# Layernorm of the next block interleaved with the residual row tiles, and its transposes with the output matmuls

### Which function is being tuned?

```python
def _layernorm(x, axis=-1, eps=1e-05):
    m = jnp.mean(x, axis=axis, keepdims=True)
    v = jnp.var(x, axis=axis, keepdims=True)
    return (x - m) / jnp.sqrt(v + eps)

x = x + attention(_layernorm(x), wq, wk, wv, wo)             # rotary, causal, 32 heads
x = x + low_rank_feed_forward(_layernorm(x), U1, V1, U2, V2, b1, b2)
x = x + latent_attention(_layernorm(x), ...)
x = x + low_rank_feed_forward(_layernorm(x), U1, V1, U2, V2, b1, b2)
x = x + selective_scan(_layernorm(x), ...)
x = x + (_layernorm(x) @ nf4_weights.T + bias)
x = x + grouped_query_attention(_layernorm(x), Wq, Wkv, Wo, bo)
x = x + (_layernorm(x) @ nf4_weights.T + bias)
```

### What was edited?

`ln_vector`, `ln_tensor` and their calls between blocks are split by tile. `residual_vector` follows each residual add with that tile's statistics and with the normalising of the tile in front. The output matmuls of each block are followed, from the second tile on, by the transposes of the tile in front. The feed-forward's outputs go to banks 0 and 1 instead of 6 and 7. The waits for `lap` stand before the last tile's normalising and copy, and before the next block's work.

```diff
+def ln_stats(dve, m, s, i, t):
+    n = NT * i + t
+    if i > 0:
+        dve.wait_ge(s.x_updated, NT * (i - 1) + t + 1)
+    dve.bn_stats(m.stats[:, t, :], m.x[:, t, :]).then_inc(s.ln_stats, 1)
+    dve.wait_ge(s.ln_stats, n + 1)
+    dve.bn_aggr(m.mv[:, t, :], m.stats[:, t, :]).then_inc(s.ln_aggr, 1)
+
+def ln_norm(dve, m, s, i, t):
+    n = NT * i + t
+    dve.wait_ge(s.ln_rstd, n + 1)
+    if n >= 2:
+        dve.wait_ge(s.ln_turned, n - 1)
+    dve.tensor_scalar(m.xn[:, t % 2, :], m.x[:, t, :], m.mv[:, t, 0:1], m.rstd[:, t:t + 1],
+                      ALU.subtract, ALU.mult).then_inc(s.ln_xn, 1)
+
+def ln_turn(pe, m, s, i, t):
+    n = NT * i + t
+    pe.wait_ge(s.ln_xn, n + 1)
+    if n >= 2:
+        pe.wait_ge(s.ln_copied, n - 1)
+    for c in range(NC):
+        mm = pe.transpose(m.bank[:, 6 + t % 2, c * P:(c + 1) * P],
+                          m.xn[:, t % 2, c * P:(c + 1) * P], m.ident[:, :])
+    mm.then_inc(s.ln_turned, 1)
...
-def residual_vector(dve, m, s, i, made, bank, k=None):
+def residual_vector(dve, m, s, i, made, bank, k=None, normed=True, lap=0):
     for t in range(NT):
         dve.wait_ge(made, t + 1)
...
         dve.tensor_tensor(m.x[:, t, :], m.x[:, t, :], m.bank[:, bank(t), :],
                           ALU.add).then_inc(s.x_updated, 1)
+        if normed:
+            ln_stats(dve, m, s, i + 1, t)
+            if t >= 1:
+                ln_norm(dve, m, s, i + 1, t - 1)
+    if lap:
+        dve.wait_ge(s.lap, lap)
+    if normed:
+        ln_norm(dve, m, s, i + 1, NT - 1)
...
     (output_tensor)
         mm.then_inc(a.out_made, 1)
+        if t == 1:
+            pe.wait_ge(a.out_copied, NT)
+        if t >= 1:
+            ln_turn(pe, m, s, a.i + 1, t - 1)
+    ln_turn(pe, m, s, a.i + 1, NT - 1)
...
     (feed_tensor)
-        pe.matmul(m.bank[:, 6 + t % 2, :], m.zT[:, t * P:(t + 1) * P], m.V2[:, :],
+        pe.matmul(m.bank[:, t % 2, :], m.zT[:, t * P:(t + 1) * P], m.V2[:, :],
                   start=True, stop=True).then_inc(f.out_made, 1)
+        if t >= 1:
+            ln_turn(pe, m, s, f.i + 1, t - 1)
+    ln_turn(pe, m, s, f.i + 1, NT - 1)
...
     (scan_tensor; latent_output_tensor and nf4_tensor likewise)
         mm.then_inc(s.scan_out_made, 1)
+        if t >= 1:
+            ln_turn(pe, m, s, LN_S + 1, t - 1)
+    ln_turn(pe, m, s, LN_S + 1, NT - 1)
```

More of the change, by code:

```diff
@@ L282, in __init__ @@
         self.rep_c = [sem(f"rep_c_{k}") for k in range(4)]
+def ln_stats(dve, m, s, i, t):
[12 more added lines that the diff above has]
+                      ALU.subtract, ALU.mult).then_inc(s.ln_xn, 1)
 def ln_vector(dve, m, s, i):
+    dve.wait_ge(s.x_loaded, 16)
     for t in range(NT):
[L290 to L303, removed]
+        ln_stats(dve, m, s, i, t)
+        if t >= 1:
+            ln_norm(dve, m, s, i, t - 1)
+    ln_norm(dve, m, s, i, NT - 1)
 def ln_gpsimd(pool, m, s, i):
@@ L313, in ln_gpsimd, with ln_scalar @@
                            ALU.pow).then_inc(s.ln_rstd, 1)
+def ln_turn(pe, m, s, i, t):
[7 more added lines that the diff above has]
+    mm.then_inc(s.ln_turned, 1)
 def ln_tensor(pe, m, s, i):
     for t in range(NT):
[L318 to L328, removed]
+        ln_turn(pe, m, s, i, t)
+def ln_scalar(act, m, s, i, lap=0):
     for t in range(NT):
+        if lap and t == NT - 1:
+            act.wait_ge(s.lap, lap)
         act.wait_ge(s.ln_turned, NT * i + t + 1)
@@ L1091, in nf4_tensor @@
         mm.then_inc(made, 1)
+        if t >= 1 and i == LN_N1:
+            ln_turn(pe, m, s, i + 1, t - 1)
+    if i == LN_N1:
+        ln_turn(pe, m, s, i + 1, NT - 1)
 def kv_tensor(pe, m, s, wkv):
@@ L1616, in _ @@
                 add_bias_gpsimd(pool, m, s, LN_F1, 0, 0)
-                pool.wait_ge(s.lap, 1)
                 ln_gpsimd(pool, m, s, LN_M)
                 add_bias_gpsimd(pool, m, s, LN_M, 1, 1)
+                pool.wait_ge(s.lap, 1)
                 latent_gpsimd(pool, m, s, attM)
-                pool.wait_ge(s.lap, 2)
                 ln_gpsimd(pool, m, s, LN_F2)
@@ L1647, in _ @@
                 feed_scalar(act, m, s, ff1)
-                act.wait_ge(s.lap, 1)
-                ln_scalar(act, m, s, LN_M)
+                ln_scalar(act, m, s, LN_M, 1)
                 latent_scalar(act, m, s, attM)
@@ L1652, in _ @@
                 latent_output_scalar(act, m, attM)
-                act.wait_ge(s.lap, 2)
-                ln_scalar(act, m, s, LN_F2)
+                ln_scalar(act, m, s, LN_F2, 2)
                 feed_scalar(act, m, s, ff2)
@@ L1677, in _ @@
                 residual_vector(dve, m, s, LN_A, attA.out_made, lambda t: t % 2)
-                ln_vector(dve, m, s, LN_F1)
                 feed_vector(dve, m, s, ff1)
-                residual_vector(dve, m, s, LN_F1, ff1.out_made, lambda t: 6 + t % 2, 0)
-                dve.wait_ge(s.lap, 1)
-                ln_vector(dve, m, s, LN_M)
+                residual_vector(dve, m, s, LN_F1, ff1.out_made, lambda t: t % 2, 0, lap=1)
                 latent_vector(dve, m, s, attM)
                 attend_vector(dve, m, attM)
-                residual_vector(dve, m, s, LN_M, attM.out_made, lambda t: t % 2, 1)
-                dve.wait_ge(s.lap, 2)
-                ln_vector(dve, m, s, LN_F2)
+                residual_vector(dve, m, s, LN_M, attM.out_made, lambda t: t % 2, 1, lap=2)
                 feed_vector(dve, m, s, ff2)
-                residual_vector(dve, m, s, LN_F2, ff2.out_made, lambda t: 6 + t % 2, 2)
-                ln_vector(dve, m, s, LN_S)
+                residual_vector(dve, m, s, LN_F2, ff2.out_made, lambda t: t % 2, 2)
                 scan_vector(dve, m, s)
                 residual_vector(dve, m, s, LN_S, s.scan_out_made, lambda t: 2 + t)
-                ln_vector(dve, m, s, LN_N1)
                 residual_vector(dve, m, s, LN_N1, s.n1_made, lambda t: t, 3)
-                ln_vector(dve, m, s, LN_KV)
                 next_pass(dve, "dve")
@@ L1701, in _ @@
                 residual_vector(dve, m, s, LN_G, attG.out_made, lambda t: t % 2, 0)
-                ln_vector(dve, m, s, LN_N2)
-                residual_vector(dve, m, s, LN_N2, s.n2_made, lambda t: t, 1)
+                residual_vector(dve, m, s, LN_N2, s.n2_made, lambda t: t, 1, normed=False)
                 next_pass(dve, "dve")
@@ L1729, in _ @@
                 output_tensor(pe, m, s, attA, m.wA[:, 3], lambda pe: None)
-                ln_tensor(pe, m, s, LN_F1)
                 feed_tensor(pe, m, s, ff1)
                 pe.wait_ge(s.lap, 1)
-                ln_tensor(pe, m, s, LN_M)
                 latent_tensor(pe, m, s, attM)
@@ L1737, in _ @@
                 pe.wait_ge(s.lap, 2)
-                ln_tensor(pe, m, s, LN_F2)
                 feed_tensor(pe, m, s, ff2)
-                ln_tensor(pe, m, s, LN_S)
                 scan_tensor(pe, m, s)
-                ln_tensor(pe, m, s, LN_N1)
                 nf4_tensor(pe, m, s, LN_N1, s.n1_made)
-                ln_tensor(pe, m, s, LN_KV)
                 kv_tensor(pe, m, s, wgkv)
@@ L1752, in _ @@
                 output_tensor(pe, m, s, attG, wgo, lambda pe: None)
-                ln_tensor(pe, m, s, LN_N2)
                 nf4_tensor(pe, m, s, LN_N2, s.n2_made)
```

### What did one profiled run look like?

One profiled execution on the slowest core, in us unless ns is written; L12 is line 12 of the kernel. 1 busy time (PEld: TensorE's weight loads), 2 busy tenths in 40 slices (PEclk: granted clock), 3 DMA queues, 4 the chain that ended last, 5 costly groups with the idle time before them and its releaser, 6 DMA issues.

```text
span 4474.0 us, 43204 instructions
## 1 busy us (share of the span) xinstructions
PE 3426.2 (77%) x15732; PEld 1564.2 (35%) x15776; DVE 2707.5 (61%) x3893; ACT 1636.0 (37%) x2731; POOL 929.2 (21%) x752
## 2 busy tenths in 40 slices
PE   1897876678978766689787666897886668796978
PEld 0442332234423322344233223443332234343444
DVE  6636469935464699354646993546469936363544
ACT  0443433314434333144352331443523315352434
POOL 5000016610000166100001662000016620101010
PEclk6897989988979899889798998897989988887979
DMA  3010010020100100201001002010000020101010
GB/s 111 1 61 1 1 38 28 10 66 1 61 1 1 38 21 17 66 1 61 1 1 34 18 24 66 1 61 1 1 28 17 31 52 2 24 2 24 2 24 11
DMA packets 121580, 113.28 MB, mean 25 GB/s; under 512 B 80172, under 2 KB 85016, under 8 KB 121240
## 3 DMA queue, kind: packets, MB, share of 16 engines
q1 hardware_dynamic: 121368, 110.43, 7.9%
HBM read 98.88 MB, written 10.75 MB: 25 GB/s over the span
## 4 chain that ended last, share of the span: by engine, by line
PE 53%; DVE 34%; ACT 5%; issue 4%; DMA 2%; another core or an unknown queue 1%; SPq 1%; DVEq 0%; ACTq 0%
DVE banks L1318 13%; PE banks L465 6%; DVE arena L1325 6%; PE banks L509 6%; DVE row_max L557 5%; PE banks L492 4%; PE banks L1123 4%; PE banks L687 4%; PE banks L1045 3%; PE banks L323 3%; PE banks L1089 3%; PE banks L1174 2%; PE banks L867 2%; PE banks L668 2%; PE banks L1035 2%
## 5 line engine op out<-in xcount | busy, mean ns | idle before, releaser
L557 DVE TENSOR_REDUCE row_max<-banks 128x1 f32<-128x512 f32 (+3 forms) x1216 | 761.6, 658 | 252.6 <-PE banks L468 159.4
L622 ACT ACTIVATE arena<-banks 128x512 f32<-128x512 f32 (+1 forms) x1216 | 658.5, 578 | 569.6 <-PE banks L495 360.2
L1167 PE MATMUL banks<-arena,ident 128*128 128x512 f32 x1024 | 535.1, 650 | 349.5 <-DVE arena L1325 349.2
L1249 POOL TENSOR_TENSOR arena<-arena 128x1024 f32<-128x1024 f32 x256 | 604.9, 2363 | 522.5 <-DVE banks L1318 383.1
L1318 DVE TENSOR_TENSOR_SCAN banks<-banks,arena 128x1024 f32<-128x1024 f32 x256 | 588.1, 2297 | 36.4 <-ACT banks L1223 7.4
L310 POOL TENSOR_SCALAR ln_rstd<-ln_mean_var 128x1 f32<-128x1 f32 x144 | 33.0, 229 | 2731.7 <-DVE ln_mean_var L296 2731.7
L465 PE MATMUL banks<-arena 128*128 128x512 bf16 (+4 forms) x1500 | 523.6, 374 | 63.4 <-DVE row_max L557 32.1
L1223 ACT ACTIVATE banks<-arena,A 128x511 f32<-128x511 f32 x512 | 332.1, 681 | 567.7 <-DVE banks L1318 512.7
L492 PE MATMUL banks<-arena 128*128 128x512 bf16 (+4 forms) x1528 | 463.4, 333 | 18.6 <-ACT arena L622 12.3
L1167 PEld LDWEIGHTS banks<-arena,ident 128*128 128x128 f32 x1024 | 188.5, 201 | 689.1 <-DVE arena L1325 531.9
L323 PE MATMUL banks<-ident,xn 128*128 128x128 f32 x576 | 135.9, 420 | 303.4 <-DVE xn L302 266.3
(11 more groups left out here) (166 smaller groups left out, 4288.3 us busy)
## 6 DMA issues: line engine op xcount, KB each, us to landing
arena<-state_rows SPq DMA_DIRECT2D x64, 512.0 KB, 3.9
arena<-in_W_inT SPq DMA_DIRECT2D x8, 2048.0 KB, 11.7
arena<-in_W_outT SPq DMA_DIRECT2D x4, 2048.0 KB, 10.9
x_res<-in_x SPq DMA_DIRECT2D x4, 1024.0 KB, 5.4
arena<-in_wq SPq DMA_DIRECT2D x4, 1024.0 KB, 9.0
arena<-in_wk SPq DMA_DIRECT2D x4, 1024.0 KB, 10.4
arena<-in_wv SPq DMA_DIRECT2D x4, 1024.0 KB, 12.5
arena<-in_wo SPq DMA_DIRECT2D x4, 1024.0 KB, 14.5
```

What stands on the lines that cost most here:

```text
L557: dve.tensor_reduce(m.mx[:, hg % 2, v:v + tile.heads], m.bank[:, u % 2, tile.all()].rearrange("p (g n) -> p g n", g=tile.heads), AX.X, ALU ...
L622: act.activation(a.probs[:, i % SLOTS, tile.all()], m.bank[:, 2 + i % 3, tile.all()], ACT.Exp, scale=a.scale).then_inc(a.exped, 1)
L1167: mm = pe.matmul(m.bank[:, 6, :], m.ident[:, :], m.prod[:, u % 2, x, :], start=False, stop=(k == 3 and x == 1))
L1249: pool.tensor_tensor(m.drive[:, u % 2], m.xs[:, j, :].unsqueeze(1).to_broadcast([P, 2, S]), m.brep[:, 2 * k:2 * k + 2, :], ALU.mult).then_ ...
```

### How long did it take before?

| | |
|---|---|
| time, median of 3 runs | 4475.03 us (4471.91 to 4477.47) |
| profiled execution | 4475.97 us, span 4474.0 us |
| TensorE matmul busy | 3426.2 us (77%) |
| VectorE busy | 2707.5 us (61%) |
| ScalarE busy | 1636.0 us (37%) |
| GpSimd busy | 929.2 us (21%) |
| chain that ended last | PE 53%, DVE 34%, ACT 5%, issue 4% |
| mean granted TensorE clock | 0.882 of full speed |

### Did it help?

New time over old: 1.0211, so slower.

The changed kernel takes 4568.98 us (median of 4 runs, 4562.77 to 4572.97) against 4473.47 us for the kernel before, measured beside it: a ratio of 1.0211, with a 95% interval of 1.0193 to 1.0229. It is about 95 us slower. The direction was the one forecast; the time lies above the forecast range of 4512 to 4555 us.

The account below looks back on a forecast made before the run. At the 28 hand-overs the work runs alone in one line, so TensorE's waits move the end. +32 us at 16 and +26 us at 12 sum to +58 us, or 4533 us, between 4512 and 4555.

Parts of the forecast that it names:

- The direction: Whole kernel: slower, with chance 0.91, against 0.05 for faster and 0.04 for the same.
- The stops: At hand-overs between blocks, TensorE waits for VectorE after output matmuls 1, 2 and 3, 2.05 us each, 6.15 for three.
- the rival reading: Waits fit under the matmuls at the 16 long hand-overs, tail 6 us for 8, about 4440 us; faster had 0.05.
- The long hand-overs: 16 hand-overs after first attention, scan, NF4 and grouped attention: 10.1 us against 8.0, about +2.0 each, +32 us.
- The short hand-overs: 12 hand-overs after feed-forward and latent blocks: about 14.2 us against 11.6, taken as +2.2 each, +26 us.
- a tile's matmul: Output matmul of one tile at the 12 feed-forward and latent hand-overs: 0.87 us, two pieces of 13.90/32.
- the prediction's sum of 14.2: Feed-forward and latent hand-overs, first output matmul to next block: residual, VectorE tiles, normalising, transposes, matmul and wait, about 14.2 us.
- The clock as a mere widening: TensorE, idling in more places, may be granted a lower clock; this only widens the range upward, with no size given.

### Why the direction was right and the size too small

The kernel became 95 us slower because TensorE, whose instructions run in order, was made to wait three times in each of the 28 hand-overs for a tile that VectorE normalises only after the residual add and statistics of the matmul just finished. The trace of the changed kernel shows mostly 2.17 us of idle time ahead of the transposes behind a matmul group (2.85 behind the first pair at short hand-overs), and over all hand-overs TensorE's idle time rose from 134.3 to 215.5 us. With the transposes alone put back behind all output matmuls, the kernel took 4425.71 us, not 4568.98, and was faster than the kernel before (ratio 0.9899). With the transposes left among the matmuls but one tile later, it took 4418.72 us (0.9879).

The forecast of 4533 us came out 36 us too low because its sum had the waits and the transposes but left the output matmuls at their old time: behind the stops they ran at a lower granted clock, and over all hand-overs they took 33.4 us more.

- **The stops.** The prediction read from the queues that TensorE would stop behind matmuls 1, 2 and 3 and priced a stop at 2.05 us. That held in the main: most stops took 2.17 to 2.18 us, with 1.55 us from the residual add to the normalising where 1.43 had been read. It also held that the rival reading, stops hidden under the matmuls and about 4440 us, was excluded by the order of the instructions; it became true, at 4419 us, as soon as that order was moved by one tile.
- **The long hand-overs.** The prediction gave 16 of them (first attention, scan, NF4 and grouped attention, four batch rows each) +2.0 us each for waits and transposes, 32 us. They took +2.5, +3.7, +2.4 and +2.3 us, 44 us in all. Idle time and transposes made up 24 us of this, less than forecast. The other 20 us are the output matmuls, which the sum left at their old time. At the end of the first attention the same hand-over, with 7.9 us of idle time both times, took 24.40 us in one batch row and 27.78 in another. The granted clock (the first number behind the last bracket) was 1.00 in the one and 0.88 in the other, and the output matmuls took 14.23 and 17.41 us, for 13.90 before the change. So being cut into groups by the stops costs the matmuls little, 0.33 us here, and the lower clock costs them more, 3.2 us:

```profile
1196.53:1224.31 27.78, 19.89 (x50) 8.72 (x48) 8.14 (x16) 3.19 (x6) 5.08 (x10) 0.88 0.57 204
2118.03:2142.43 24.40, 16.50 (x50) 7.36 (x49) 8.15 (x16) 3.19 (x6) 5.08 (x10) 1.00 0.66 233
```

- **The short hand-overs, and the step that failed.** The prediction gave the 12 hand-overs behind the feed-forwards and the latent attention +2.2 us each, 26 us, with a tile's matmul priced at 0.87 us, read where TensorE had been busy. They took +4.7, +2.9 and +4.3 us, 47.5 us in all. The mis-sized term is that matmul. From the first feed-forward to the latent attention it took 1.87 and 1.92 us behind the stops, at a granted clock of 0.51 and 0.50, the lower level of 1.2 GHz; at the two other kinds of short hand-over it took 1.24 to 1.92 us in the first batch row. What 1.87 and 1.92 us exceed the 0.87 by is 2.05 of the 2.4 us by which the first of these hand-overs, at 16.6 us, exceeds the prediction's sum of 14.2. Smaller misses partly cancel: a wait of 0.69 us for the last tile was not in the sum, and the transposes took less than priced. With the stops filled by matmuls that nothing reads, the granted clock was 1.00, a tile's matmul 1.02 us and the hand-over 14.06 us.
- **The sum of both, and luck in it.** Over all 28 hand-overs idle time and transposes rose by 57.7 us, where the whole forecast was 58; the output matmuls took 33.4 us more, for which the sum had nothing. That is the shortfall. The match of the first part is partly luck: it came to 24 us at the long hand-overs for 32, and to 34 at the short ones for 26.
- **The clock as a mere widening.** The prediction said that idling may lower the clock and let that only widen its range. The trace of the kernel before held a price already: from the first feed-forward to the latent attention, the output matmuls ran at 1.00, and the stretch behind them, with one wait of 4.48 us and the transposes, had 0.84:

```profile
336.41:340.34 3.93, 3.89 (x8) 1.27 (x8) 2.07 (x4) 0.00 (x0) 0.00 (x0) 1.00 0.00 0
340.34:348.19 7.85, 3.10 (x18) 2.82 (x18) 5.72 (x13) 1.68 (x3) 4.73 (x10) 0.84 0.00 0
```

As an estimate from these rows and the 0.87 us, one more matmul time for each tile behind a stop, 12 times two, would have put about 21 us more into the sum. The traces have 13.5 us there, since the latent attention's output matmuls were slow before the change too (5.41 us for the 3.89 of the feed-forward), and 20 us at the long hand-overs.

The Trainium skill, in "TensorE: Matmul & The Clock Gate", Part 1: The HAM clock gate, states that "the default state is throttled, and activity releases the throttle". This case agrees: more work on TensorE in the same places raised the granted clock from 0.76 to 1.00 over the hand-over from the first feed-forward to the latent attention, and the kernel became 45 us faster.

The other side of the stop was moved as well. With TensorE's order left as changed and VectorE normalising each tile before the next residual add, the long hand-overs fell below those of the kernel before (32.33 us for 35.68 at the scan's end) and the short ones stayed above (14.59 for 11.92), 4480.04 us in all. What counts here is how much matmul work lies between the matmul that makes a tile and the transposes that use it: a matmul group of 3.4 us or more hid VectorE's work of about 3.2 us on a tile, one of about 0.9 us did not.

Left open is where the clock falls in stretches that no experiment edited. Two untouched long hand-overs grew by 1.3 and 2.9 us when the short ones were filled, 17 us over the four batch rows. The second feed-forward took 35.4 to 36.3 us at 0.93 to 0.96 in the changed kernel and in all four experiments, for 33.92 at 1.00 before, 6 to 9 us over the batch rows. No run here isolates these.

### What carries over to other kernels?

When work of two engines is interleaved, write down for each instruction in an in-order queue which instruction of the same queue it needs, through the other engine, and how far ahead that one stands. If it is the one just issued, the other engine's whole chain is exposed each time; one tile more of distance turned a loss of 2.1% into a gain of 1.2% here. Price matmuls behind a stop at the clock that stops leave, not at the clock of a busy stretch.

### What did the runs show of the hardware that was not expected?

Idle TensorE time cost more than itself: where stops of 2.17 to 2.85 us alternate with the matmuls of one tile, these took 1.24 to 1.92 us in the first batch row, at a granted clock of 0.77 to 0.50, for 1.02 at 1.00, and filling the stops with 6.5 us of matmuls that nothing reads shortened the hand-over from the first feed-forward to the latent attention from 16.64 to 14.06 us. The clock's fall is not the same each time the code runs: the hand-over behind the first attention took 24.39, 24.40, 24.90 and 27.78 us in the four batch rows of the changed kernel, with the same 7.9 us of idle time in each.
